# Weights loaded one phase ahead, and 192 input features contracted as 128 + 64 rows instead of 96 + 96

## The diff under test

- A normalisation that feeds a projection (attention 0, 1, 2 and the scan) now transposes features 0 to 127 onto 128 partitions (`R.top`) and features 128 to 191 onto 64 partitions. Blocks of 512 tokens with an even number hold these 64 on partitions 0 to 63, odd blocks on 64 to 127. The weights hold their last 64 rows twice, once for either half (`halved`).
- `project_heads` and `mamba_in` issue products in fours: four matmuls over 128 rows, then four over 64 rows that alternate between the lower and the upper half. TensorE waits for free banks, and signals, once for each four.
- The V products run in another order: for each image and each of the two halves of output rows (`e`), the four 128-row matmuls and then the four 64-row ones.
- Weights of the projections, of the output projections, of the dense layer of the third feed-forward and of the scan are issued one phase ahead of their use. Two small phases (`f2b`, `half`) go, and their work moves into neighbouring phases.
- `attend` of attention 0 and 2 contracts over 32 rows, 16 of which are padding, instead of 16.
- The scan keeps three of its scratch tiles in the space of `xnT`, and its `win` weights in a tile of their own.

```diff
+def side(b):
+    return slice(HALF * (b % 2), HALF * (b % 2) + HALF)
+def rest_of(R, b, lo=0, hi=BLK):
+    o = TOK + (b // 2) * BLK
+    return R.top[side(b), o + lo:o + hi]
+def beside(work, block):
+    low = [w for w in work if block(w) % 2 == 0]
+    high = [w for w in work if block(w) % 2 == 1]
+    return [w for two in zip(low, high) for w in two]
...
-def normalise(nc, R, tag):
+def normalise(nc, R, tag, halves=False, ahead=None):
...
+            if c == 0:
+                return eng_copy(R.top[:, g * 512:(g + 1) * 512], ps[g * KC + c][:])
+            return eng_copy(rest_of(R, g), ps[g * KC + c][0:HALF, :])
...
+            if ahead is not None:
+                @block.sync
+                def _(sp):
+                    ahead(sp)
...
-                for n in range(total):
-                    if n == nT:
-                        pe.wait_ge(s.wv, have_v)
-                    if turn and 8 <= n < nT + 8:
-                        pe.wait_ge(s.made, 4 * ((n - 8) // 2 + 1))
-                    elif 8 <= n < nT + 8:
-                        pe.wait_ge(s.a, n - 7)
...
-                        for c in range(KC):
-                            last = nc.tensor.matmul(ps[n % 8][:], w[:, c, g * P:(g + 1) * P],
-                                                    R.xnT[:, c, b * BLK:(b + 1) * BLK],
-                                                    start=(c == 0), stop=(c == KC - 1))
+            tiles = [(8 * a + 4 * c + j, q) for a in range(2) for j in range(4) for c in range(2) for q in range(halves)]
...
+                for first in range(0, total, 4):
+                    four = range(first, first + 4)
+                    if first == nT:
+                        pe.wait_ge(weights.wv_loaded, have_v)
+                    if turn and 8 <= first < nT + 8:
+                        pe.wait_ge(s.made, 2 * (first - 4))
+                    elif 8 <= first < nT + 8:
+                        pe.wait_ge(s.a, first - 4)
+                    elif first >= nT + 8:
+                        pe.wait_ge(s.v, first - nT - 4)
+                    if first < nT:
+                        for n in four:
+                            g, b = order[n]
+                            nc.tensor.matmul(ps[n % 8][:], w[:, 0, g * P:(g + 1) * P], R.top[:, b * BLK:(b + 1) * BLK],
+                                             start=True, stop=False)
+                        for n in beside(four, block_of):
+                            g, b = order[n]
+                            last = nc.tensor.matmul(ps[n % 8][:], w[side(b), 1, g * P:(g + 1) * P], rest_of(R, b),
+                                                    start=False, stop=True)
                     else:
-                        t, q = divmod(n - nT, halves)
                         for i in range(images):
-                            lo = t * P + (q + i) * SEQ
                             for e in range(2):
-                                for c in range(KC):
-                                    last = nc.tensor.matmul(ps[n % 8][64 * e:64 * e + 64, i * cols:(i + 1) * cols],
-                                                            R.xnT[:, c, lo:lo + SEQ], wv[:, c, e * cols:(e + 1) * cols],
-                                                            start=(c == 0), stop=(c == KC - 1), skip_group_check=True)
-                    last.then_inc(s.mm, 1)
...
+                                for n in four:
+                                    t, q = tiles[n - nT]
+                                    lo = t * P + (q + i) * SEQ
+                                    nc.tensor.matmul(out(n), R.top[:, lo:lo + SEQ], wv[:, 0, e * cols:(e + 1) * cols],
+                                                     start=True, stop=False, skip_group_check=True)
+                                for n in beside(four, block_of):
+                                    t, q = tiles[n - nT]
+                                    lo = t % 4 * P + (q + i) * SEQ
+                                    last = nc.tensor.matmul(out(n), rest_of(R, t // 4, lo, lo + SEQ),
+                                                            wv[side(t // 4), 1, e * cols:(e + 1) * cols],
+                                                            start=False, stop=True, skip_group_check=True)
+                    last.then_inc(s.mm, 4)
...
-        attend(nc, R, "a0a", [(qk[:, 0:3], qk[:, 3:6])], D // HEADS, (D // HEADS) ** -0.5, V[:], 32, aT[:])
+        heads = HeadWeights(nc, m, "a0", 6, 6 * 32, True)
+        outs = OutWeights(nc, m, "a0", 3)
+        normalise(nc, R, "n0", halves=True,
+                  ahead=lambda sp: heads.load(sp, I["a0_wT"], I["a0_bT"], I["a0_wV"], I["a0_bV"]))
+        project_heads(nc, R, "a0p", heads, [qk[:, g] for g in range(6)], V[:])
+        attend(nc, R, "a0a", [(qk[:, 0:3], qk[:, 3:6])], 32, (D // HEADS) ** -0.5, V[:], 32, aT[:],
+               lambda sp: outs.load(sp, I["a0_wO"], I["a0_bO"]))
...
+            normalise(nc, R, "nf2", ahead=ahead)
+            patch_ffn(nc, R, "f2p", dense, patch, patch_loaded, lambda sp: weights.load(sp, I))
...
+                normalise(nc, R, "na3", halves=True, ahead=lambda sp: ins.load(sp, I))
+                mamba_in(nc, R, ins, xp, lambda sp: scan.load(sp, I))
+            mamba_scan(nc, R, scan, xp, yg, lambda sp: outs.load(sp, I))
+        mamba_out(nc, R, outs, yg)
...
-        ln = m.sb("ln", [P, DC, BLK])
+        ln = R.top[:, 5 * BLK:5 * BLK + DC * BLK].rearrange("p (c n) -> p c n", c=DC)
...
-        dA = m.sb("dA", [P, RA, BLK])
+        dA = R.top[:, 0:RA * BLK].rearrange("p (a n) -> p a n", a=RA)
```

More of the change, by code:

```diff
@@ L35 @@
 KP = D // KC
+HALF = D - P
 NB = 4
@@ new lines, with __init__, load, semaphores @@
+class OutWeights:
+    def __init__(self, nc, m, tag, G):
+        self.w = m.sb("out_w", [P, G, D])
+        self.bb = m.sb("out_b", [P, D])
+        self.w_loaded = nc.alloc_semaphore(f"{tag}_out_w")
+        self.b_loaded = nc.alloc_semaphore(f"{tag}_out_b")
+    def load(self, sp, wO, bO):
+        sp.dma_start(self.w[:], wO).then_inc(self.w_loaded, 16)
+        sp.dma_start(self.bb[:], row(bO)).then_inc(self.b_loaded, 16)
+    def semaphores(self):
+        return [self.w_loaded, self.b_loaded]
@@ L376, in project_heads @@
+def project_heads(nc, R, tag, weights, outs, V, turn=None):
     G = len(outs)
@@ L379, in project_heads @@
     images = 2 // halves
-    table, pairs = turn if turn else (None, [(g, g + 1) for g in range(0, G, 2)])
+    pairs = turn if turn else [(g, g + 1) for g in range(0, G, 2)]
     order = [(g, b) for pair in pairs for b in range(NB) for g in pair]
     with Mem(nc, tag) as m:
[L383 to L387, removed]
+        w, wv, bt, bv, cs = weights.w, weights.wv, weights.bt, weights.bv, weights.cs
         ps = [m.ps(f"p{k}", [P, 512]) for k in range(8)]
@@ L394, in product @@
             return spare[:, (4 * n + k) % 6]
[L396 to L408, removed]
+        with phase(nc, tag, "mm", "a", "v", "made", "turned", also=weights.semaphores()) as (block, s):
@@ new lines, in _, with block_of @@
+                pe.wait_ge(weights.w_loaded, have)
+                def block_of(n):
+                    return order[n][1] if n < nT else tiles[n - nT][0] // 4
+                for first in range(0, total, 4):
[17 more added lines that the diff above has]
+                                                    start=False, stop=True)
@@ L501, in _, with project_out @@
                         nc.vector.tensor_tensor(dst, src, bv[:].unsqueeze(1).broadcast_to([P, images, cols]), ALU.add).then_inc(s.v, 1)
-def project_out(nc, R, tag, aT, G, wO, bO):
+def project_out(nc, R, tag, aT, G, weights):
     with Mem(nc, tag) as m:
-        w = m.sb("w", [P, G, D])
-        bb = m.sb("bb", [P, D])
+        w, bb = weights.w, weights.bb
         ps = [m.ps(f"p{k}", [P, 512]) for k in range(8)]
[L510 to L514, removed]
+        with phase(nc, tag, "mm", "hb", "v", also=weights.semaphores()) as (block, s):
             @block.gpsimd
             def _(pool):
-                pool.wait_ge(s.b, 16)
+                pool.wait_ge(weights.b_loaded, 16)
                 nc.gpsimd.tensor_tensor(R.h[:], R.h[:], bb[:].unsqueeze(1).broadcast_to([P, TILES, D]),
@@ L523, in _ @@
             def _(pe):
-                pe.wait_ge(s.w, 16)
+                pe.wait_ge(weights.w_loaded, 16)
                 for t in range(TILES):
@@ L538, in _, with attend @@
                     nc.vector.tensor_tensor(R.h[:, t], ps[t % 8][:, 0:D], R.h[:, t], ALU.add).then_inc(s.v, 1)
-def attend(nc, R, tag, pairs, krows, scale, V, vw, aT, causal=None, keep=None):
+def attend(nc, R, tag, pairs, krows, scale, V, vw, aT, ahead, causal=None, keep=None):
     NP = 4
@@ L573, in banks, with _ @@
             return ap.rearrange("p (j g) -> p j g", j=4)
[L575 to L578, removed]
+        with phase(nc, tag, "s", "tri", "p", "mxd", "ex", "pn", "t", "eA", "pv", "oT", "oX", "v", "sums", "g", "vc", "z", "ow", "rc", "ho") as (block, s):
+            @block.sync
```

(172 more changed lines are left out.)

267 lines of the change are left out of this document (121 added, 146 removed).

## The computation

```python
h = tokenizer(x)                                # 2048 x 192
for attn, ffn in layers:                        # four layers
    h = h + attn(_layernorm(h))
    h = h + ffn(_layernorm(h))
# attn 0 (12 heads of 16) and attn 2 (12 heads of 16, with a 64x64 iterative inverse)
qkv = x @ qkv_w.T + qkv_b
attn = softmax(q @ k.T * hd ** -0.5)
out = (attn @ v) @ proj_w.T + proj_b
# attn 1 (12 heads of 64, causal): Q and K are rotated after their projection
Q = rope(einsum('btc,hcd->bthd', x, W_Q) + b_Q)
# attn 3 (a bidirectional state-space scan)
xp = x @ bm_in_w.T + bm_in_b                    # 192 -> 2 x 192
mo = (mamba(x_f) + flip(mamba(flip(x_b)))) @ bm_out_w.T + bm_out_b
# ffn 2, patch tokens
patch_out = gelu(patch_tokens @ moe0_W1 + moe0_b1) @ moe0_W2 + moe0_b2
```

## The kernel as it stood

| what | value |
|---|---|
| device time, median of 3 | 3174.25 us (3167.16 to 3174.96) |
| the profiled execution, its own time | 3169.99 us |
| the profiled execution, its span | 3167.8 us |
| TensorE matmuls busy | 2595.8 us (82% of the span) |
| VectorE, ScalarE, GpSimd busy | 1741.6, 1072.0, 1212.7 us |
| first projection (attention 0), stage 117 to 190 us | TensorE 66.44 us of 73.00 |
| second projection (attention 1), stage 629 to 766 us | TensorE 127.41 us of 137.00 |
| third projection (attention 2), stage 1367 to 1440 us | TensorE 59.22 us of 73.00 |
| input projection of the scan, stage 2029 to 2063 us | TensorE 29.40 us of 34.00 |
| waits of TensorE put down to a weight's transfer at the starts of attention 0's, 1's and 2's output projections, the scan and the scan's output | 4.7, 6.8, 4.4, 8.0 and 7.4 us |

### Profiler output for the unedited kernel

The page is one execution under the profiler, slowest core; times in us unless marked ns, Lnnn a source line. Parts: engine busy times, 40 slices in busy tenths (PEclk is TensorE's granted clock), DMA queues, the critical chain, the costliest instruction groups (busy, mean ns, idle before and its releaser), DMA issues. The chain is left out here.

```text
span 3167.8 us, 63588 instructions
## 1 busy us (share of the span) xinstructions
PE 2595.8 (82%) x24406; PEld 1828.7 (58%) x24406; DVE 1741.6 (55%) x3339; ACT 1072.0 (34%) x1779; POOL 1212.7 (38%) x1001
## 2 busy tenths in 40 slices
PE   4776699698778699977899969768988888966598
PEld 4465599645664599845799958323333333323597
DVE  5454300166724622218777721339999999996222
ACT  2343144300622021123333322146655666542121
POOL 3021155361203033303566600026666666663154
PEclk9888699898979599988999988879998889998699
DMA  5000366400011255410000030011211111110365
GB/s 135 25 2 6 104 169 167 115 15 3 3 25 43 52 134 140 111 31 3 3 5 4 5 100 1 8 34 44 48 47 43 44 44 44 47 47 10 97 157 130
DMA packets 87352, 177.79 MB, mean 56 GB/s; under 512 B 15446, under 2 KB 51306, under 8 KB 83658
## 3 DMA queue, kind: packets, MB, share of 16 engines
q1 hardware_dynamic: 65626, 152.61, 17.8%
q0 software_dynamic: 21504, 22.03, 3.8%
HBM read 152.83 MB, written 23.35 MB: 56 GB/s over the span
## 5 line engine op out<-in xcount | busy, mean ns | idle before, releaser
L2295 POOL TENSOR_TENSOR ms_H<-ms_H,ms_Cs 128x512 f32<-128x512 f32 x384 | 487.6, 1298 | 314.0 <-DVE ms_H L2505 314.0
L2372 PE MATMUL ms_y<-ms_H,ident 128*128 128x512 f32 x768 | 420.9, 668 | 111.3 <-POOL ms_H L2295 68.3
L2372 PEld LDWEIGHTS ms_y<-ms_H,ident 128*128 128x128 f32 x768 | 143.5, 204 | 366.0 <-POOL ms_H L2295 263.0
L2440 ACT ACTIVATE ms_dA<-ms_dt,ms_A 128x504 f32<-128x504 f32 x384 | 265.6, 711 | 195.7 <-DVE ms_H L2505 192.2
L2505 DVE TENSOR_TENSOR_SCAN ms_H<-ms_dA,ms_x 128x512 f32<-128x512 f32 x256 | 296.9, 1200 | 6.4 <-ACT ms_dA L2440 6.1
L1191 POOL TENSOR_TENSOR nw_T<-nw_N,nw_i 128x384 f32<-128x384 f32 x192 | 188.2, 1012 | 102.6 <-DVE nw_N L1305 96.1
L1448 PE MATMUL f1e_u<-f1e_xT,f1e_wu 96*128 96x256 f32 x768 | 171.3, 383 | 0.9 <-ACT f1e_xT L1474 0.9
L2499 DVE TENSOR_TENSOR ms_x<-ms_w,ms_du 128x512 f32<-128x512 f32 x256 | 163.9, 686 | 14.1 <-PE ms_w L2334 12.2
L1448 PEld LDWEIGHTS f1e_u<-f1e_xT,f1e_wu 96*128 96x128 f32 x768 | 147.4, 193 | 21.2 <-issue 1.3
L1264 ACT ACTIVATE nw_Q<-nw_p 128x384 f32<-128x384 f32 x192 | 94.1, 490 | 187.9 <-PE nw_p L1210 187.9
L2505 DVE TENSOR_TENSOR_SCAN ms_H<-ms_dA,ms_w 128x512 f32<-128x512 f32 x128 | 152.6, 1192 | 0.0
(11 more groups left out here) (504 smaller groups left out, 4942.2 us busy)
## 6 DMA issues: line engine op xcount, KB each, us to landing
ms_Cs<-ms_C SPq DMA_DIRECT2D x128, 256.0 KB, 3.3
f1e_wu<-in_f_up SPq DMA_DIRECT2D x16, 1152.0 KB, 7.5
f0e_wu<-in_f_up SPq DMA_DIRECT2D x24, 576.0 KB, 4.1
f0e_wd<-in_f_down SPq DMA_DIRECT2D x24, 576.0 KB, 5.6
f3e_wu<-in_f_up SPq DMA_DIRECT2D x16, 768.0 KB, 5.7
f1e_wd<-in_f_down SPq DMA_DIRECT2D x16, 576.0 KB, 8.5
tok_xt<-in_x SPq DMA_DIRECT2D x16, 480.0 KB, 4.3
f3e_wd<-in_f_down SPq DMA_DIRECT2D x16, 384.0 KB, 6.1
```

Of the source, the lines that this page charges most:

```text
L2295: nc.gpsimd.tensor_tensor(H[:, q % RD], H[:, q % RD], Cs[:, n % RC], ALU.mult).then_inc(s.hc, 1)
L2372: nc.tensor.matmul(py[c][:], R.ident[:], H[:, (n * DC + c) % RD], start=(n == 0), stop=(n == NS - 1)).then_inc(s.yy, 1)
L2440: nc.scalar.activation(seqs(dA[:, q % RA])[:, :, 1:], seqs(dts[:, b, c])[:, :, 1:], ACT.Exp, scale=A[:, c, n:n + 1]).then_inc(s.ea, 1)
```

## Expected

The prediction took TensorE to set the pace where the change acts. From 3174 us it took 43 us for overlapping 64-row matmuls and 45 us for weight waits, giving 3086 us, range 3055 to 3128.

## Timing with the edit

The kernel now needs 1.4% less time.

| kernel | median us | ratio to the kernel before, 95% interval |
|---|---|---|
| before | 3172.34 | 1 |
| the change | 3128.22 | 0.9861 [0.9843, 0.9879] |

The change saves 44.1 us, 1.4%. The prediction said 3086 us with 3055 to 3128, so the gain is half of the 88 us that its terms add up to (43 + 45 us), and the time lies just above the range. The profiled span went from 3167.8 to 3124.4 us.

A forecast was written before the change was run, and what follows sets the result against it.

The forecast's parts named there:

- the order of the V products: V of the three attentions: eight matmuls of one half in a row lose some overlap, row pairs gain; counted as nothing.
- Q, K and the scan's projection gain 43 us: Attention 0 and 2, and the scan: 8 to 11 us each and 6 us; attention 1: 18 us; together about 43 us.
- 13 units of work instead of 16: Q, K and scan projection: four 64-row matmuls of a four count as two and a little, since row groups overlap.
- forecast of 66 us for Q and K of attention 1: Attention 1's Q and K would fall from 85.9 us to about 66 us, counted as 18 us.
- VectorE's rotation: Attention 1's Q and K: VectorE's rotation, 65.4 us busy, would take over as the limit at about 66 us.
- Waits for weights shrink by about 45 us: Ten phase starts waiting 71.8 us for weights: about 45 us goes; an estimated 2.5 us each of draining and barrier stays.
- Padding the keys is worth nothing: Attention scores: padding keys gains nothing, because the row groups stay four.

## Looking back

### Why the prediction was wrong

**The main cause: the order of the V products, which the prediction counted at nothing, cost 49.7 us, as much as Q and K and the scan's input projection gained (49.0 us).** The change issues sixteen V instructions for one half of the output rows before it turns to the other. The engine had overlapped the two halves, 162 ns for a 384-column instruction in attention 1; in the new order a 128-row one costs 349 ns. With the two halves alternating again, and nothing else touched, V of the three attentions goes from 123.15 to 63.44 us and the kernel saves 101.9 us on the kernel before, at 3065.65 us, instead of 44.1 us at 3128.22 us; with the new order alone put into the kernel before, that one goes from 3167.52 to 3211.68 us. V ran at the full granted clock, 1.00, before and after, so the clock is not the cause.

Point by point:

- *64-row matmuls on the two halves of the partitions overlap; Q, K and the scan's projection gain 43 us.* The overlap is right: a 64-row instruction costs 248 ns beside 463 ns of a 128-row one. But the 49.0 us measured have a second cause, which the prediction did not count. In the kernel before these four parts, behind their waits for weights, spent 3 to 7 us at 1.2 GHz at or just behind their start, and their granted clock was 0.93, 0.96, 0.93 and 0.94; in the changed kernel it was 1.00 in all four. By these shares an estimated 11 us of the gain is clock, and 38 us is overlap, which is what the prediction's 13 units of work instead of 16 make of the 204.3 us of before. That the 43 us came so near is partly luck. So is the forecast of 66 us for Q and K of attention 1, which met 66.72 us. It was to come from VectorE's rotation taking over as the limit, although 13 of 16 units of 85.9 us are 69.8 us, more than VectorE's 65.4 us. It did not take over: TensorE was busy for 66.69 us of the 66.72.
- *Waits for weights shrink by about 45 us.* Right in sum, not in each place. The idle time of TensorE ahead of the ten stages that had waited for weights was 71.8 us and is 27.0 us. Nine of them fall from 64.4 to 17.1 us, 1.5 to 3.0 us each, where the prediction had left 2.5 us. The tenth, the scan's output, rises from 7.4 to 9.9 us: GpSimd's additions, which used to wait for the same weights, now run beside VectorE's, and twelve of VectorE's take 18.6 us instead of 7.31 us. With GpSimd held back until these are done they take 7.3 us again and the wait is 5.0 us.
- *V: the new order loses part of the overlap of the two output halves, the row pairs gain; I count nothing.* This is the step that failed. The prediction saw the overlap and saw that the order breaks it, and then set loss against gain without pricing either. The trace of the kernel before had the prices: 128-row instructions at 335 ns (384 columns scaled from 447 ns for 512) and 64-row ones at half of that make 128 x 335 + 128 x 168 ns = 64 us for attention 1, against 41.6 us; measured were 66.63 us.
- *Padding the keys is worth nothing.* Right: the scores of attention 0 take 14.9 us as against 15.0 us.

The terms as measured, -49.0 - 44.8 + 49.7, give -44.1 us, which is the measured difference; so close a match is partly luck, since other stages shift by some microseconds. The first matmuls of the dense layer, whose granted clock rose from 0.96 to 1.00, are busy for 41.8 us instead of 44.4 us. The loop of the scan takes longer: from its first to its last bfloat16 product 755.1 us instead of 752.0 us, and 754.6 us with the V order mended. Its cause stays open; no run was made for it.

The Trainium skill's page "TensorE: Matmul & The Clock Gate", Part 3, "The mechanism", says that matmuls keep strict program order in start and end. By that rule a run of four on one half could hide one instruction at each change of half, which makes three steps of 322 ns for four instructions, or an estimated 240 ns for one; measured were 162 ns in runs of four, so here the measurement decides against it. The Trainium skill's page "TensorEngine Tiling (Array Packing)", "Key Properties", says that changing the tiling mode drains the engine; the trace agrees: in the changed kernel the first instruction behind a change between 64 and 128 rows starts 412 to 416 ns after the last one ahead of it, in place of 322 ns, and none of the other half overlaps. A 128-row instruction costs 349 ns there, and 270 ns where the half changes between equal row counts.

### What to carry to other kernels

When small matmuls overlap because they lie in different parts of the array, the order of issue is part of their price: let the parts alternate from one matmul to the next, and put equal shapes together. A profile shows lost overlap as busy time divided by count that moves towards the mean of one while that mean and the idle time stay as they were. And when a transfer is moved ahead, look at every engine that had waited for it: another may now start sooner and slow down the one that sets the pace. A wait can also cost more than its idle time: look at the granted clock of the work right behind it.

### What the runs showed of the hardware

- Where the output half changed between equal row counts, the last four instructions of one half ran beside the first four of the other, so the first of the new half started ahead of three that were issued before it. 384-column float32 instructions, 322 ns alone, cost 162 ns in runs of four with 96 rows, 251 ns in runs of sixteen with 96 rows, 259 ns with 128 rows in runs of eight, and 175 ns with 128 rows in strict alternation.
- Four quarters of the array work at once: 64-row, 64-column instructions that alternate in rows and in output halves cost 95 ns, where pairs in rows alone cost 188 ns.
- TensorE's granted clock was 0.50 in the first 6.6 us of attention 1's Q and K behind a wait of 9.7 us, with 853 ns for a 512-column float32 instruction; from there on it was 1.00 and an instruction took 429 ns. Behind 1.6 us of idle time the same part started at 1.00.
- VectorE's 128x512 float32 additions of two SBUF operands took about 2290 ns beside GpSimd's additions and 680 to 690 ns without. The Trainium skill's page "GPSIMD Engine Reference", "Key points", says that GpSimd shares its SBUF interfaces with VectorE, which tells on VectorE instructions with two SBUF inputs; these numbers agree.
